# A graph-attention layer: a block's edge-shift products issued later, and half of the order matrices made by ScalarE

### Which function is being tuned?

```python
h = (x @ W).reshape(n, HEADS, OUT_DIM)
a_src = jnp.einsum('nhc,hc->nh', h, att_src)
a_dst = jnp.einsum('nhc,hc->nh', h, att_dst)
e = jax.nn.leaky_relu(a_src[src] + a_dst[dst], NEG_SLOPE)
m = jax.ops.segment_max(e, dst, num_segments=n)
e = jnp.exp(e - m[dst])
denom = jax.ops.segment_sum(e, dst, num_segments=n)
alpha = e / (denom[dst] + 1e-16)
out = jax.ops.segment_sum(h[src] * alpha[:, :, None], dst, num_segments=n)
```

### What does the change do?

In `to_edges` TensorE loads the 16 tile numbers of a block once, at its first group, in place of four for each group. Where the next group opens a new block (`late`), `to_edges` for it is issued after the second of the four sums of the current group, and not ahead of the group; VectorE makes the three z steps for it after its four chunks and not between them. In `places` VectorE makes two of the four order matrices; ScalarE makes the other two as relu(1 - |rank - position|), with two activations of 128 x 128 and one of 128 x 256. The positions are spaced by 2, so the values are the same.

```diff
@@ -25,6 +25,7 @@
 LEAD = 15
 LR = 96
 BEFORE = 80
+LATE = 1
 assert T1 % BL == 0 and LR % BL == 0
 HW = D + H
 XW = D + 2 * H
@@ -143,6 +144,7 @@
         ohb = place(2 * BL * NL // 2).bitcast(bf16).rearrange("p (u n) -> p u n", u=2 * BL)
         lof = arena[:, taken_words[0]:taken_words[0] + T1 // 2].bitcast(f16)
         sg = place(G * P // 2).bitcast(f16).rearrange("p (u e) -> p u e", u=G)
+        apart_ = place(2 * P // 2).bitcast(f16).rearrange("p (u e) -> p u e", u=2)
         sorting = place(G * P // 2).bitcast(f16).rearrange("p (u e) -> p u e", u=G)
         best = place(BL * 16).bitcast(bf16).rearrange("p (u k) -> p u k", u=BL)
         zz = place(P)
@@ -245,8 +247,9 @@
         gath_h = [sem(f"gath_h{u}") for u in range(2 * G)]
 
         keys_in, keys_turned, keys_kept = sem("keys_in"), sem("keys_turned"), sem("keys_kept")
+        apart_done = sem("apart_done")
         keyed, signed, ranked_in, collected = sem("keyed"), sem("signed"), sem("ranked_in"), sem("collected")
-        sorting_ready, ordered, decoded = sem("sorting_ready"), sem("ordered"), sem("decoded")
+        sorting_ready, sorting_act, ordered, decoded = sem("sorting_ready"), sem("sorting_act"), sem("ordered"), sem("decoded")
         scol_ready, spread_out, scanned, zt_done = sem("scol_ready"), sem("spread_out"), sem("scanned"), sem("zt_done")
         best_ready, best_out, merged = sem("best_ready"), sem("best_out"), sem("merged")
         shifted, fz_ready, fac_ready = sem("shifted"), sem("fz_ready"), sem("fac_ready")
@@ -437,13 +440,20 @@
                 if s <= T1 // G:
                     act.wait_ge(ranked_in, G * s)
                     if s > 1:
-                        act.wait_ge(sorting_ready, G * (s - 1))
+                        act.wait_ge(sorting_ready, 2 * (s - 1))
+                        act.wait_ge(sorting_act, s - 1)
                     got = act.activation(ranks, PS[:, 3, 0:G], ACT.Copy)
                 if s > 1:
                     if (s - 2) // G > 1:
                         act.wait_ge(decoded, (s - 2) // G - 1)
                     got = act.activation(sorted_pay[:, (s - 2) % (2 * G), :], PS[:, 3, G:3 * G], ACT.Copy)
                 got.then_inc(collected, 1)
+                if s <= T1 // G:
+                    act.wait_ge(collected, s)
+                    for u in range(2):
+                        act.activation(apart_[:, u, :], iota2, ACT.Abs, scale=-1.0, bias=ranks[:, 2 + u:3 + u]).then_inc(apart_done, 1)
+                    act.wait_ge(apart_done, 2 * s)
+                    act.activation(sorting[:, 2:4, :], apart_, ACT.Relu, scale=-1.0, bias=onesf[:, 0:1]).then_inc(sorting_act, 1)
 
             def source_terms(b):
                 for q in range(G):
@@ -649,7 +659,8 @@
                     mm(PS[:, 3, u:u + 1], sg[:, u, :], one16[:, 0:1], start=True, stop=True).then_inc(ranked_in, 1)
 
             def ordering(h):
-                pe.wait_ge(sorting_ready, G * h + G)
+                pe.wait_ge(sorting_ready, 2 * h + 2)
+                pe.wait_ge(sorting_act, h + 1)
                 pe.wait_ge(collected, h + 1)
                 for u in range(G):
                     n = G * h + u
@@ -685,15 +696,18 @@
                     last = pe.transpose(PS[:, 0, to:to + P // 2].bitcast(bf16), ohb[:, (G * g + u) % (2 * BL), :], identb[:, :])
                 last.then_inc(oht_ps, 1)
 
+            tiles = {}
+
             def to_edges(g):
-                tiles = loads(pe, mybir.EngineType.PE, tile_of[0][0:1, G * g:G * g + G], NT - 1)
+                if g % G == 0:
+                    tiles[g // G] = loads(pe, mybir.EngineType.PE, tile_of[0][0:1, G * g:G * g + BL], NT - 1)
                 pe.wait_ge(oht_ready, g + 1)
                 pe.wait_ge(shifted, g // G + 1)
                 if g:
                     pe.wait_ge(z_ready, g)
                 for u in range(G):
                     to = u * 2 * H
-                    mm(PS[:, 1, to:to + 2 * H], ohT[:, u, :], ADC[g // G % 2][:, ds(tiles[u], 1), :].rearrange("p a k -> p (a k)"),
+                    mm(PS[:, 1, to:to + 2 * H], ohT[:, u, :], ADC[g // G % 2][:, ds(tiles[g // G][G * (g % G) + u], 1), :].rearrange("p a k -> p (a k)"),
                        start=True, stop=True).then_inc(adc_done, 1)
 
             def sums(g, u):
@@ -716,7 +730,8 @@
             to_edges(0)
             for g in range(T1 // G):
                 b, q = g // G, g % G
-                if g + 1 < T1 // G:
+                late = q == 3 and b + 1 < NB
+                if g + 1 < T1 // G and not late:
                     to_edges(g + 1)
                 if g + 2 < T1 // G:
                     turn_onehots(g + 2)
@@ -728,6 +743,8 @@
                     ordering(g + LEAD - 2)
                 for u in range(G):
                     sums(g, u)
+                    if late and u == LATE:
+                        to_edges(g + 1)
                     if b + 1 < NB:
                         if q == 0 and u == 3:
                             spread_block(b + 1)
@@ -1029,7 +1046,7 @@
                 dve.wait_ge(collected, s)
                 if s > 1:
                     dve.wait_ge(ordered, G * (s - 1))
-                for u in range(G):
+                for u in range(2):
                     ts(sorting[:, u, :], iota2, ranks[:, u:u + 1], ALU.is_equal).then_inc(sorting_ready, 1)
 
             def by_chunk(x):
@@ -1182,7 +1200,7 @@
                     rows, to = ring[b % 2][:, G * q + u, :], scaled[:, G * (g % 2) + u, :]
                     tt(to[:, 0:D].rearrange("p (h c) -> p h c", h=H), rows[:, 0:D].rearrange("p (h c) -> p h c", h=H),
                        to[:, D:HW].rearrange("p (h o) -> p h o", o=1).broadcast_to([P, H, HC]), ALU.mult).then_inc(hp_ready, 1)
-                    if u and g + 1 < T1 // G:
+                    if u and g + 1 < T1 // G and not late:
                         z_step(g + 1, u - 1)
                     beside(b, q, u)
                 if q == 2 and b + 1 < NB:
@@ -1190,6 +1208,9 @@
                     largest(b + 1, 10)
                     keep(b + 1)
                     shift(b + 1)
+                if late:
+                    for k in range(3):
+                        z_step(g + 1, k)
                 if q == 3 and b + 3 < NB:
                     decode_sorted(b + 3, 4)
                 if g + LEAD <= T1 // G:
```

### Where does the old version spend its time?

How to read it: one execution, slowest core, us unless ns; L and a number is a source line. 1 busy time by engine, 2 the same in 40 slices (tenths; PEclk the granted TensorE clock), 3 DMA queues, 4 the chain that set the end, 5 groups by cost and what they waited for, 6 DMA issues and landing times.

```text
span 2741.3 us, 40843 instructions
## 1 busy us (share of the span) xinstructions
PE 2203.8 (80%) x8381; PEld 1236.0 (45%) x8381; DVE 1707.3 (62%) x6436; ACT 725.8 (26%) x2073; POOL 1626.6 (59%) x1658
## 2 busy tenths in 40 slices
PE   5899757777777777737999999999999687777871
PEld 2433345545555555513444445555555343333430
DVE  7599868888888888787200025555545555555557
ACT  0399723333333332112333322222222000000000
POOL 1187064454444454577777437777777677777770
PEclk7899757766666766669999999999999767777665
DMA  1100232222222222314344457766666533333342
GB/s 63 50 1 0 67 89 70 71 75 68 64 70 67 73 69 71 46 37 144 135 147 149 150 164 206 205 202 204 203 205 202 108 104 105 105 104 106 104 102 60
DMA packets 149394, 292.06 MB, mean 107 GB/s; under 512 B 39298, under 2 KB 58100, under 8 KB 149236
## 3 DMA queue, kind: packets, MB, share of 16 engines
q0 software_dynamic: 72448, 165.59, 24.6%
q1 hardware_dynamic: 76788, 124.61, 12.4%
HBM read 178.22 MB, written 111.85 MB: 106 GB/s over the span
## 4 chain that ended last, share of the span: by engine, by line
PE 35%; POOL 7%; DVE 5%; DMA 5%; issue 3%; ACT 0%; DVEq 0%; POOLq 0%; ACTq 0%
PE PS L548 35%; POOL WR L364 7%; DMA WR<-y_table,rows_of 5%; DVE X L816 1%; DVE n L1242 1%; DVE X L813 0%; DVE ACC L813 0%; DVE ACC L1235 0%; ACT ACC L519 0%; DVE ACC L1273 0%; DVE ACC L1274 0%; DVE ACC L1275 0%; DVE ACC L1330 0%; DVE stat L813 0%; PE PS L744 0%
## 5 line engine op out<-in xcount | busy, mean ns | idle before, releaser
L548 PE MATMUL PS<-WR 128*128 128x257 f32 (+3 forms) x2556 | 1007.2, 508 | 193.3 <-DMA WR<-y_table,rows_of 92.0
L364 POOL DMA_INDIRECT WR<-y_table,rows_of x832 | 790.1, 950 | 336.7 <-issue 207.1
L548 PE MATMUL PS<-WR,arena 128*128 128x512 f32 (+1 forms) x2384 | 907.0, 516 | 31.7 <-ACT ACC L519 18.6
L548 PEld LDWEIGHTS PS<-WR 128*128 128x128 f32 (+2 forms) x2556 | 525.8, 234 | 650.7 <-DMA WR<-y_table,rows_of 316.3
L1299 DVE TENSOR_TENSOR ACC<-ACC,PS 128x257 f32 x816 | 346.2, 424 | 449.9 <-PE PS L548 437.1
L368 POOL DMA_INDIRECT order_table<-load,spot x392 | 427.8, 1091 | 240.4 <-issue 124.6
L548 PEld LDWEIGHTS PS<-WR,arena 128*128 128x128 f32 (+1 forms) x2384 | 362.6, 161 | 442.3 <-issue 285.6
L364 POOL DMA_INDIRECT WR<-h_table,idx x208 | 198.4, 954 | 272.8 <-DVE WR L1183 153.2
L364 POOL DMA_INDIRECT arena<-h_table,idx x208 | 198.9, 956 | 200.8 <-DVE WR L1183 150.6
L548 PE MATMUL PS<-ADC,WR 128*128 x832 | 154.0, 322 | 133.2 <-DVE ADC L816 98.4
L813 DVE TENSOR_SCALAR WR<-spots,lo_of 128x128 f32<-128x128 f16 x832 | 257.3, 310 | 0.1
(11 more groups left out here) (207 smaller groups left out, 1747.6 us busy)
## 6 DMA issues: line engine op xcount, KB each, us to landing
y_table<-ACC SPq DMA_DIRECT2D x200, 256.0 KB, 2.0
y_table<-WR SPq DMA_DIRECT2D x200, 256.0 KB, 2.8
WR<-y_table,rows_of POOLq DMA_INDIRECT x832, 3.0
order_table<-load,spot POOLq DMA_INDIRECT x392
WR<-L_gnn_Wf SPq DMA_DIRECT2D x2, 2048.0 KB, 11.1
WR<-L_gnn_Wb SPq DMA_DIRECT2D x2, 2048.0 KB, 12.6
WR<-h_table,idx POOLq DMA_INDIRECT x208, 2.8
arena<-h_table,idx POOLq DMA_INDIRECT x208, 2.8
```

Of the source, the lines that this page charges most:

```text
L364: pool.indirect_dma_start(out=to, out_offset=None, in_=table, in_offset=bass.IndirectOffsetOnAxis(ap=column, axis=0)).then_inc(done, 16)
L548: return pe.matmul(*args, **kw)
```

### What were the times without the change?

| | us |
|---|---|
| median of three runs | 2742.73 |
| the profiled execution | 2743.26 |
| its span | 2741.3 |
| PE busy in the span | 2203.8 (80%) |
| VectorE (DVE) busy in the span | 1707.3 (62%) |
| ScalarE (ACT) busy in the span | 725.8 (26%) |
| 800 to 1000 us, in the attention loop: PE / DVE / ACT busy of 200 | 152.73 / 166.90 / 66.03 |
| mean granted TensorE clock there | 0.69 of full |

### What was expected?

The prediction took VectorE and TensorE to bound the attention loop by turns. About 7 us lost in the loop and 4 us ahead of it made about 11 us; half was taken, giving 2748 us, 2724 to 2764 in 8 cases of 10.

### What happened to the run time?

New time over old: 1.0178, so slower.

The kernel became slower: 2794.09 us, median of four runs (2783.39 to 2796.02), against 2743.39 us before (2740.07 to 2745.74). The ratio is 1.0178, 95% interval 1.015 to 1.0206. Forecast were 2748 us, with a range of 2724 to 2764 us.

The account below looks back on a forecast made before the run.

Parts of the forecast that it names:

- ScalarE's three new instructions are hidden in the loop: In the attention loop ScalarE's new instructions, about 1.2 us a group, were to add no time.
- The late products only bring TensorE 0.8 to 1.1 us later to the next group: At a block's end the last two sums stand behind the products, ending at 819.7 us against 818.9 before.
- VectorE's saving only lengthens its waits: In three of a block's four groups VectorE waits anyway; of 38 us saved, about 0.55 us a block is kept.
- The net loss of 7 us that was forecast for the loop: TensorE's 0.8 to 1.1 us lateness less 0.55 us kept: about 0.3 us a block, over 25 blocks.
- The ordering ahead of the loop: Ahead of the loop ScalarE idles only 0.67 us a group; seven groups, each some 0.5 us longer, cost about 4 us.
- The clock: At a block's end TensorE waits 5.02 us for the shifts and its clock falls to half; no separate cost was given.
- The bet of half the sum: For the whole kernel, half of the about 11 us loss was taken, as starts of single instructions are uncertain.

### Why was the prediction wrong?

**Main cause.** The kernel took 2794.09 us in place of 2743.39 us. Of these 51 us, about half came from one register load and about half from a queue's order. TensorE loads 16 tile numbers (1105 ns in place of 332 ns) between a block's second sum and the late products, once a block. The late products alone took 2765.47 us; with four numbers loaded there instead, and all else late, the kernel took 2738.80 us. And ScalarE makes its order matrices ahead of the copy that TensorE needs to spread the next block. This half alone took 2769.49 us; with that copy moved ahead of the order matrices it took 2745.21 us. With both moved, the changed kernel took 2725.85 us and not 2794.09 us.

**"ScalarE's three new instructions are hidden in the loop": wrong, the first step that failed.** Their length, given as 1.2 us a group, was right: 0.69 + 0.51 us. ScalarE also had the room: it was busy for 250.02 of 788 us of the loop before. But the cost was put at nothing without a look at what stands behind them in the queue. In one group of four that is the copy for the spread, TensorE waited for it in each of the loop's 25 blocks, and ScalarE's half alone cost 27 us, nearly all of it in the loop.

**The late products only bring TensorE 0.8 to 1.1 us later to the next group: wrong, the second step that failed.** The forecast set the products and the sums end to end. TensorE's lateness was smaller: in the blocks looked at its last sum ended 8.01 us after the shifts and 7.37 us before the change, 0.64 us later, as the products fill time in which TensorE had waited for scaled rows (0.85 and 0.59 us ahead of two of the sums). What the forecast lacked is the load of the tile numbers, which the change makes four times as wide and puts in the middle of this chain, and VectorE's wait for the products behind it. The load shows as a gap of 0.87 us in TensorE's weight loads; VectorE's first z step waited 28.0 us in all in place of 4.9 us. With the load made short or moved the whole 23 us of this half went. The lateness of the products costs nothing measurable by itself: with four loads a group they came to a ratio of 0.999 (0.9976 to 1.0004).

**VectorE's saving only lengthens its waits: right for the change as made, wrong as a limit, and the saving was over-sized.** The two order matrices less were to save 38 us. The order matrices on VectorE fell from 78.3 to 45.9 us, by 32.4 us, and all of its work by 21.8 us; the other 10.6 us are not accounted for. VectorE was busy for 652.30 of 788 us of the loop before and for 595.73 after, and its waits for sums grew from 58.6 to 68.2 us, as was said. (The row that was read as such a wait, 1.09 us at 822.61, names no releaser; the 58.6 us in 71 waits do.) But once the two costs on TensorE's path were gone, the kernel gained 16 us on the one before. The net loss of 7 us that was forecast for the loop had the wrong sign for the rest of the change.

**The ordering ahead of the loop: right in mechanism, 2.5 us in place of about 4 us.** ScalarE has little idle time there, so its new instructions lengthen each group. The first merge of maxima came at 372.8 and not at 370.3 us. A group grew by 0.49 us, about the 0.5 us forecast, and the later groups disappeared in the wait for the gather, which shrank from 8.36 to 5.18 us.

**The clock: seen, but its return was not priced.** TensorE falls to 1.2 GHz (granted clock 0.50) by a block's shifts, for which it waits 5 us, as the prediction said. What was missed is how much longer it can stay there. The full clock came back 7.4 us after the shifts in the median block before the change and 23.1 us after them with it; with both moves it was 14.6 us. From 480 to 1130 us the mean granted clock was 0.68 before and 0.62 after. How much of the 51 us this makes up no run isolates. The Trainium skill, page "TensorE: Matmul & The Clock Gate", section "HAM oscillation", describes the same pattern, a wait in each step that starts the next step at the low clock; this trace agrees, with 0.50 granted in the first group of the block shown, before and after.

**The bet of half the sum.** The forecast loss of 11 us was halved because single starts are uncertain. But the two terms left out could only add time, and the range ended 30 us too low.

### What carries over to other kernels?

- When instructions go to an engine with idle time, don't compare their length with that time. List what stands behind them in that engine's queue and who waits for it, in every kind of step, the rare ones too; then put them behind the item that another engine waits for.
- Price the loads of registers as work in the queue: sixteen numbers in one load cost less in all than four loads of four, but are one long stop. Put them where the engine waits anyway.
- When a change of two halves is slower, run each half alone and then each with its suspect moved: here that turned +51 us into -16 us.

### What did the runs show of the hardware?

- A load of 4 values into TensorE's registers took 332 ns and one of 16 took 1105 ns (medians), so 64 ns for each further value. In these traces TensorE's weight load stood idle while the load of the tile numbers stood ahead of its products: 0.86 us with 16 values, 0.18 us with 4, no gap with the load moved away.
- A stop of 0.86 us in TensorE's work at the half clock went with a much later return of the full clock: 20.1 us after a block's shifts in the median block in place of 14.2 us without it (late products alone, load of 16 and of 4).
- Two activations of 128 x 128 took 0.69 us and one of 128 x 256 0.51 us beside Sign, Copy and Exp, with no more table loads than before (two in the whole kernel, before and after). The Trainium skill, page "ScalarE: Activation LUTs", section "Table sets: the hidden batching unit", says that functions such as relu and abs are in every set; the trace agrees.
